# One comparison in place of seven for a group's one-hot matrices, with the seven units innermost

## The chip, the cores and the metric

The kernel runs on one core of one Trainium2 chip. The metric is the device time of one execution in microseconds (us); less is better.

## The reference, cut to what matters

There are 12,500 nodes with 64 features and 200,000 edges, sorted by `dst`. Two blocks are computed, each with a residual. Block 0 is two mean-aggregating convolutions, block 1 sends a small network's output along each edge and averages it by `src`:

```python
def _sage_conv(x, src, dst, Wl, Wr, b):
    agg = jax.ops.segment_sum(x[src], dst, num_segments=N)
    cnt = jax.ops.segment_sum(jnp.ones((src.shape[0],), x.dtype), dst, num_segments=N)
    mean = agg / jnp.maximum(cnt, 1.0)[:, None]
    return mean @ Wl.T + b + x @ Wr.T
...
inp = jnp.concatenate([n_embed[senders], n_embed[receivers], e_embed], axis=-1)
h = jax.nn.relu(inp @ W1 + b1)
msg = h @ W2 + b2
return _segment_mean(msg, senders, n_embed.shape[0])
```

The gathers `x[src]` and the sums over edges are what the change touches. The kernel does both with matrix products against one-hot matrices.

## The kernel before, in words

**Tiling.** The edges are cut into 53 blocks (`NB`) of 3,840. Within a block the first convolution sorts the edges by window of the source node: there are 49 windows (`SRC_WINDOWS`) of 256 nodes (`SW`), and each window gets a unit of 128 slots, one edge to a slot. So a block has 49 units of 128 edges, taken in 7 groups (`NG`) of 7 units (`GU`). Slots that overflow are redone later in a part that does nothing with these inputs. All passes below run over the same 53 x 7 groups.

**The three passes over the blocks.** `conv(..., sorting=True)` is the first convolution and also does the sorting (`Sorting`), `conv(..., sorting=False)` is the second convolution, and `sum_edges` is the edge network. In a trace their names begin with conv and edge; the first convolution ends at about 1,990 us, the second lies between 2,095 and 2,952 us, the edge pass between 3,050 and 5,330 us. Small projections lie between them.

**One group in a convolution.** VectorE (DVE) makes `hot_t` (L962, two instructions of 128x896): for each of the two halves of a window a one-hot of the node number over the slots, with nodes in the partitions. TensorE (PE) multiplies it with the node features (L841, 14 products of 192 columns: three bfloat16 parts of each feature), which gathers the rows of the slots. ScalarE (ACT) copies them to `rows` (L917). VectorE also makes `hot_d` (L970, the line that is changed): slots in the partitions, 7 units of 256 destination numbers, one instruction of 128x256 per unit, which compares the constant row `nodes_b` (1 to 256) with the destination number of the slot in `dst_of`. TensorE loads each half of a unit as weights and adds the rows up by destination (L854, 14 products of 192 or 193 columns). `hot_t` and `hot_d` have two buffers each, so VectorE may be up to two groups ahead (its waits on `expanded` and `reduced`).

**What the first convolution has besides.** VectorE's order in a block is fixed: group 1, `members` (L602, 128x1470), the sums of the block before (L976 to L980), group 2, `earlier_tiles` (L695), group 3, `add` (L989), then `choose` (L704, L707, ten of L713) behind each of the groups 3, 4 and 5, then group 6 and group 0 of the next block. The first `choose` needs TensorE's ranks, which TensorE reaches when it has worked on group 2. GpSimd (POOL) multiplies the member matrix with node numbers (L614, two instructions in a block).

**The edge pass.** It goes in slots, 7 to a block, and 5 of the 7 also carry `products`. In a slot TensorE does, in this order: `turn` (L1181) and `products` (L1192, L1199), `sum_up` (L1226: for each unit and half, three products of 64 or 65 columns with weights from `hot`, 42 in all) for the group two slots back, and `expand` (L1211, 42 products of 64 columns). VectorE does: `hot_t` (L1356), `hot_b` (L1333, in five slots), `rest_of_first` (L1367), `make_hot` (L1376, the other line that is changed: 7 instructions of 128x256), `third_part` (L1380), `add_edges` (L1363, waits for `expand`), `add_sums` (L1388, waits for `sum_up`). ScalarE makes the bfloat16 parts between L1363, L1367 and L1380. GpSimd issues the scatter of the block's rows to the buffer `sorted_edges` in device memory, 30 indirect DMAs per block (L1162), each once ScalarE has put its rows into `rows` (L1264). ScalarE in turn overwrites such a buffer only when the scatter of the block before has landed (L1263), and the groups of a block are read back (L1137) when all its scatters have landed.

The source and destination numbers reach `src_of` and `dst_of` through one ScalarE copy per block (L1291, L925), as float32. `nodes_b` is made once (L413).

## Time and profile before

| | |
|---|---|
| median of 3 runs | 5400.67 us (5376.95 to 5444.05) |
| the profiled execution: time, span | 5376.02 us, 5374.2 us |
| granted TensorE clock over the span | 0.911 |
| VectorE busy | 4826.3 us (90%), 15,413 instructions |
| TensorE products busy | 4229.1 us (79%), 70,672 instructions |
| TensorE weight loads busy | 3993.4 us (74%) |
| ScalarE busy | 2106.4 us (39%) |
| GpSimd busy | 2058.5 us (38%), 1,718 instructions |
| L970 (7 per group, two passes) | 5,194 instructions, 1084.6 us busy, 281 ns mean |
| L1376 (7 per group, one pass) | 2,597 instructions, 544.3 us busy, 298 ns mean |

The busy shares are means over passes with different limits, so each pass has to be read by itself. A duration in the profile is that of one instruction from its first to its last step. On VectorE the next instruction begins some 0.1 us before the one ahead of it has ended, so a chain of instructions takes less than the sum of durations; what counts for a chain is the distance from start to start. GpSimd's low share over the span hides that nearly all of its work lies in the edge pass.

### The profile page before, as it was taken

How to read it: one execution, taken by the hardware profiler on the slowest of the kernel's cores; microseconds unless marked ns; L12 is line 12 of the kernel's file. 1: busy time of each engine (PE TensorE's matmuls, PEld its weight loads, DVE VectorE, ACT ScalarE, POOL GpSimd, SP SyncE). 2: the span in 40 equal slices, each digit the busy share in tenths (PEclk: the TensorE clock that was granted, in tenths of full speed). 3: DMA queues.
4: the chain of work that ended last, by engine and by line, in shares of the span. 5: the costliest groups of instructions: out<-in, count | busy, mean ns of one | idle time of the engine just before them, and what ended most of it. 6: DMA issues, size and time to landing. Idle time of an engine off the chain costs nothing. (4 is left out here: it accounts for less than half of the span.)

```text
span 5374.2 us, 190977 instructions
## 1 busy us (share of the span) xinstructions
PE 4229.1 (79%) x70672; PEld 3993.4 (74%) x70672; DVE 4826.3 (90%) x15413; ACT 2106.4 (39%) x4806; POOL 2058.5 (38%) x1718
## 2 busy tenths in 40 slices
PE   1677777777777778999999578888888888888886
PEld 1566666666666667999999468888888888888886
DVE  4899999999999988999999679898898888989897
ACT  2333333333333345777777332222222222222222
POOL 0111111111111101000000277777777777777772
PEclk9788888889999897999999789999898988999998
DMA  2111111111111113333332244554444544455442
GB/s 54 35 49 48 46 48 47 48 48 46 48 47 47 46 37 110 97 96 97 96 97 82 76 145 146 165 162 145 145 146 155 167 149 145 144 164 165 145 134 75
DMA packets 399525, 529.77 MB, mean 99 GB/s; under 512 B 115479, under 2 KB 372687, under 8 KB 398724
## 3 DMA queue, kind: packets, MB, share of 16 engines
q1 hardware_dynamic: 346628, 469.76, 28.1%
q0 software_dynamic: 50880, 51.30, 3.2%
q8 instruction: 429, 7.03, 0.5%
q14 instruction: 162, 1.33, 0.1%
q10 hardware_dynamic: 1426, 0.35, 0.0%
HBM read 453.98 MB, written 67.20 MB: 97 GB/s over the span
## 5 line engine op out<-in xcount | busy, mean ns | idle before, releaser
L1162 POOL DMA_INDIRECT sorted_edges<-edge_rows,edge_index x1590 | 1727.3, 1086 | 573.0 <-issue 480.0
L917 ACT CAST conv_rows<-conv_rows_ps 128x384 bf16<-128x384 f32 (+1 forms) x2968 | 1305.6, 440 | 1360.1 <-PE conv_rows_ps L841 1342.3
L841 PE MATMUL conv_rows_ps<-parts,conv_hot_t 128*128 128x192 bf16 x10388 | 1405.2, 254 | 470.6 <-DVE conv_hot_t L962 470.6
L854 PE MATMUL conv_sums<-conv_rows,conv_hot_d 128*128 128x193 bf16 (+1 forms) x10388 | 1397.3, 253 | 2.0 <-DVE conv_hot_d L970 2.0
L841 PEld LDWEIGHTS conv_rows_ps<-parts,conv_hot_t 128*128 128x128 bf16 x10388 | 905.3, 100 | 568.4 <-issue 462.2
L970 DVE TENSOR_SCALAR conv_hot_d<-nodes_b,conv_dst_of 128x256 bf16<-128x256 bf16 x5194 | 1084.6, 281 | 34.6 <-PE conv_sums L854 3.3
L854 PEld LDWEIGHTS conv_sums<-conv_rows,conv_hot_d 128*128 128x128 bf16 x10388 | 942.2, 101 | 8.5 <-DVE conv_hot_d L970 2.2
L962 DVE TENSOR_SCALAR conv_hot_t<-conv_slot_row,node_of 128x896 bf16<-128x896 bf16 x1484 | 832.3, 603 | 11.6 <-POOL acc L816 4.4
L1226 PE MATMUL edge_sums<-edge_parts,edge_hot 128*128 128x64 bf16 (+1 forms) x15582 | 599.3, 200 | 286.7 <-DVE acc L1388 270.6
L1226 PEld LDWEIGHTS edge_sums<-edge_parts,edge_hot 128*128 128x128 bf16 x15582 | 557.5, 102 | 304.3 <-DVE acc L1388 233.5
L614 POOL TENSOR_TENSOR conv_planes<-conv_member,src_no 128x1470 bf16<-128x1470 bf16 x53 | 140.1, 2643 | 1464.9 <-DVE conv_member L602 1464.9
L1211 PE MATMUL edge_a_ps<-parts,edge_hot_t 128*128 128x64 bf16 x15582 | 562.6, 199 | 10.6 <-DVE edge_hot_t L1356 9.2
L1376 DVE TENSOR_SCALAR edge_hot<-nodes_b,edge_src_of 128x256 bf16<-128x256 bf16 x2597 | 544.3, 298 | 0.0
L1211 PEld LDWEIGHTS edge_a_ps<-parts,edge_hot_t 128*128 128x128 bf16 x15582 | 527.9, 102 | 11.0 <-DVE edge_hot_t L1356 9.3
L1275 ACT CAST edge_parts<-edge_left 128x448 bf16<-128x448 f32 x371 | 212.0, 571 | 619.6 <-DVE edge_left L1367 595.9
L1271 ACT ACTIVATE edge_parts<-edge_total 128x448 bf16<-128x448 f32 x371 | 216.9, 585 | 590.6 <-DVE edge_total L1363 587.6
L1388 DVE TENSOR_TENSOR acc<-acc,edge_sums 128x455 f32<-128x455 f32 x742 | 430.8, 625 | 0.5 <-PE edge_sums L1226 0.5
L1192 PE MATMUL edge_rows_ps<-edge_attr_w,edge_attr_t 128*128 128x64 f32 x3180 | 421.7, 287 | 9.6 <-ACT edge_attr_t L1256 7.8
L1192 PEld LDWEIGHTS edge_rows_ps<-edge_attr_w,edge_attr_t 128*128 128x128 f32 x3180 | 415.1, 208 | 11.0 <-ACT edge_attr_t L1256 8.5
L1363 DVE TENSOR_TENSOR edge_total<-edge_a_ps,edge_edges 128x448 f32<-128x448 f32 x371 | 231.1, 623 | 144.2 <-PE edge_a_ps L1211 141.6
L1590 POOL TENSOR_TENSOR own_part<-acc,inv_count 128x896 f32<-128x896 f32 x7 | 15.8, 2288 | 892.1 <-issue 892.1
L1199 PE MATMUL edge_rows_ps<-edge_b_win,edge_hot_b 128*128 128x64 bf16 x9540 | 347.9, 198 | 6.6 <-issue 6.3
(162 smaller groups left out, 4330.8 us busy)
## 6 DMA issues: line engine op xcount, KB each, us to landing
conv_slot_row<-slot_rows SPq DMA_DIRECT2D x742, 224.0 KB, 3.1
edge_slot_row<-slot_rows SPq DMA_DIRECT2D x371, 224.0 KB
edge_edges<-sorted_edges SPq DMA_DIRECT2D x371, 224.0 KB
edge_dst_row<-dst_rows SPq DMA_DIRECT2D x265, 192.0 KB
edge_attr<-in_edge_attr SPq DMA_DIRECT2D x260, 192.0 KB
sorted_edges<-edge_rows,edge_index POOLq DMA_INDIRECT x1590
edge_b_win<-b_table SPq DMA_DIRECT2D x53, 96.0 KB
sorted_edges<-conv_zero SPq DMA_DIRECT2D x8, 632.0 KB, 6.1
```

What stands on the lines that cost most here:

```text
L841: mm = pe.matmul(rows_ps[i % 2][:, at:at + PARTS * D], hot_t[(h + g) % 2][:, v, u * P:(u + 1) * P], k.parts[:, 2 * (GU * g + u) + v].rearr ...
L854: mm = pe.matmul(sums[h][:, v * wide_cols:(v + 1) * wide_cols], hot_d[(h + g) % 2][:, u, v * P:(v + 1) * P], rows[i % 4][:, u - u0, 0:wide ...
L917: act.copy(rows[i % 4][:, 0:n, 0:PARTS * D], rows_ps[i % 2][:, 0:n * PARTS * D].rearrange("p (u d) -> p u d", u=n)).then_inc(copied, 1)
L962: last = dve.tensor_scalar(hot_t[hot][:, v, :], slot_row[g][:], k.node_of[:, v:v + 1], None, ALU.is_equal)
L970: last = dve.tensor_scalar(hot_d[hot][:, u, :], k.nodes_b[:], dst_of[h][:, GU * g + u:GU * g + u + 1], None, ALU.is_equal)
L1162: pool.indirect_dma_start(k.sorted, bass.IndirectOffsetOnAxis(ap=index[h][0:used, at:at + 1], axis=0), rows[j][0:used, t, :], None).then_i ...
L1192: pe.matmul(rows_ps[to][:, t, :], attr_t[to][:, t // 2, :], k.edge_attr_w[:, t % 2, :], start=(t == 0), stop=False, skip_group_check=True)
L1199: mm = pe.matmul(rows_ps[to][:, t, :], hot_b[to][:, v, t * P:(t + 1) * P], b_win[h][:, v, i * D:(i + 1) * D], start=False, stop=(t == ET - ...
L1211: mm = pe.matmul(a_ps[at][:, u, :], hot_t[at][:, v, u * P:(u + 1) * P], k.parts[:, 2 * (GU * j + u) + v, i, :], start=(v == 0 and i == 0), ...
L1226: mm = pe.matmul(to[:, 0:n], hot[at][:, u, v * P:(v + 1) * P], parts[at][:, u, i, 0:n], start=(i == 0), stop=(i == PARTS - 1), skip_group_ ...
L1376: dve.tensor_scalar(hot[at][:, u, :], k.nodes_b[:], src_of[h][:, GU * g + u:GU * g + u + 1], None, ALU.is_equal)
L1388: dve.tensor_tensor(part, part, sums[half][:, 0:GU * D1].rearrange("p (w d) -> p w d", d=D1), ALU.add).then_inc(added, 1)
```

## The change

The seven comparisons of a group become one two-tensor comparison, in the convolutions' `hot_d` and the edge pass's `hot`. Its first operand is `nodes_b`, now [128, 256, 7] with each node number seven times in a row; its second is the seven numbers of the group, read again for each of the 256 nodes; its result is [128, 256, 7] with the seven units innermost. All three are bfloat16 and advance by one element at the innermost level; for that `dst_of` and `src_of` are now bfloat16. The element count is as before, 1,792 per partition and group. TensorE takes the weights of one unit out of it with a step of seven elements (14 bytes), where they lay side by side before; the number, shape and order of its products stay. `nodes_b` is made by one instruction of 1,792 elements per partition where it had 256. The comparison waits for the same semaphores as the first of the seven did, and signals as the last did.

```diff
+def same_number(dve, k, hot, number, g):
+    return dve.tensor_tensor(hot[:], k.nodes_b[:], wide(number[:, GU * g:GU * (g + 1)], 1, [P, SW, GU]), ALU.is_equal)
...
-    k.iota_b, k.nodes_b = sb("iota_b", [P, P], BF16), sb("nodes_b", [P, SW], BF16)
+    k.iota_b, k.nodes_b = sb("iota_b", [P, P], BF16), sb("nodes_b", [P, SW, GU], BF16)
...
-                dve.tensor_scalar(k.nodes_b[:], k.iota[:], 1.0, None, ALU.add)
+                dve.tensor_scalar(k.nodes_b[:], wide(k.iota[:], 2, [P, SW, GU]), 1.0, None, ALU.add)
...
-... pair(o.tmp, "hot_d", [P, GU, SW], BF16)
+... pair(o.tmp, "hot_d", [P, SW, GU], BF16)
-        dst_of = pair(o.tmp, "dst_of", [P, SRC_WINDOWS])
+        dst_of = pair(o.tmp, "dst_of", [P, SRC_WINDOWS], BF16)
...
-                        mm = pe.matmul(sums[h][...], hot_d[(h + g) % 2][:, u, v * P:(v + 1) * P], rows[i % 4][...],
+                        mm = pe.matmul(sums[h][...], hot_d[(h + g) % 2][:, v * P:(v + 1) * P, u], rows[i % 4][...],
...
-                for u in range(GU):
-                    last = dve.tensor_scalar(hot_d[hot][:, u, :], k.nodes_b[:], dst_of[h][:, GU * g + u:GU * g + u + 1], None, ALU.is_equal)
-                last.then_inc(hot_d_made, 1)
+                same_number(dve, k, hot_d[hot], dst_of[h], g).then_inc(hot_d_made, 1)
...
-... pair(o.tmp, "hot", [P, GU, SW], BF16)
+... pair(o.tmp, "hot", [P, SW, GU], BF16)
-        src_of = pair(o.tmp, "src_of", [P, SRC_WINDOWS])
+        src_of = pair(o.tmp, "src_of", [P, SRC_WINDOWS], BF16)
...
-                        mm = pe.matmul(to[:, 0:n], hot[at][:, u, v * P:(v + 1) * P], parts[at][:, u, i, 0:n], ...)
+                        mm = pe.matmul(to[:, 0:n], hot[at][:, v * P:(v + 1) * P, u], parts[at][:, u, i, 0:n], ...)
...
-                for u in range(GU):
-                    dve.tensor_scalar(hot[at][:, u, :], k.nodes_b[:], src_of[h][:, GU * g + u:GU * g + u + 1], None, ALU.is_equal)
+                same_number(dve, k, hot[at], src_of[h], g)
```

## Rows read from the trace of the kernel before

**Rows 1.** Three stretches: start:end and length, busy us (instructions), granted clock, DMA share, GB/s.

```profile
300.00:1700.00 1400.00, 1013.88 (x10947) 868.84 (x10947) 1354.24 (x4471) 520.41 (x1353) 220.71 (x82) 0.90 0.16 47
2100.00:2900.00 800.00, 800.00 (x9616) 799.32 (x9614) 775.23 (x3173) 592.22 (x1394) 0.00 (x0) 1.00 0.32 97
3152.00:5276.00 2124.00, 1760.57 (x42690) 1738.76 (x42686) 1889.93 (x5542) 610.84 (x1263) 1658.96 (x1526) 0.91 0.48 151
```

**Rows 2.** Order of time, VectorE, first convolution: start, us, line, xcount, [idle before].

```profile
1207.99 0.67 DVE L704 TENSOR_TENSOR conv_chosen<-conv_rank_ps,conv_member 128x490 bf16<-128x490 f32 x1 [0.41 <-PE conv_rank_ps L638]
...
1228.90 1.69 DVE L602 TENSOR_TENSOR conv_member<-iota_b,src_window 128x1470 bf16<-128x1470 bf16 x1
...
1263.05 1.69 DVE L602 TENSOR_TENSOR conv_member<-iota_b,src_window 128x1470 bf16<-128x1470 bf16 x1
```

**Rows 3.** Order of time, VectorE, second convolution.

```profile
2500.85 1.46 DVE L970 TENSOR_SCALAR conv_hot_d<-nodes_b,conv_dst_of 128x256 bf16<-128x256 bf16 x7
...
2502.22 0.81 DVE L962 TENSOR_SCALAR conv_hot_t<-conv_slot_row,node_of 128x896 bf16<-128x896 bf16 x2
```

**Rows 4.** GpSimd's group from 3152 to 5276 us: xcount, busy us, mean ns, idle before.

```profile
L1162 POOL DMA_INDIRECT sorted_edges<-edge_rows,edge_index x1526 | 1659.6, 1088 | 465.3 <-issue 461.1 <-ACT edge_rows L1264 4.3
```

**Rows 5.** The list of waits, whole span: who waited for whom, us, times, longest.

```profile
ACT edge_rows L1264 <- DMA sorted_edges<-edge_rows,edge_index: 243.5, 93, 6.0
```

**Rows 6.** Order of time, VectorE, edge pass.

```profile
4503.97 0.64 DVE L1367 SCALAR_TENSOR_TENSOR edge_left<-edge_total,edge_parts 128x448 f32<-128x448 f32 x1
4504.50 1.47 DVE L1376 TENSOR_SCALAR edge_hot<-nodes_b,edge_src_of 128x256 bf16<-128x256 bf16 x7
4505.87 0.64 DVE L1380 TENSOR_TENSOR edge_parts<-edge_left,edge_parts 128x448 bf16<-128x448 f32 x1
4506.41 0.64 DVE L1363 TENSOR_TENSOR edge_total<-edge_a_ps,edge_edges 128x448 f32<-128x448 f32 x1
...
4537.43 1.47 DVE L1376 TENSOR_SCALAR edge_hot<-nodes_b,edge_src_of 128x256 bf16<-128x256 bf16 x7
4538.82 0.61 DVE L1380 TENSOR_TENSOR edge_parts<-edge_left,edge_parts 128x448 bf16<-128x448 f32 x1
```

**Rows 7.** Order of time, GpSimd, the same stretch.

```profile
4502.88 0.97 POOL L1162 DMA_INDIRECT sorted_edges<-edge_rows,edge_index  x1 [0.30 <-issue]
4504.16 1.29 POOL L1162 DMA_INDIRECT sorted_edges<-edge_rows,edge_index  x1 [0.31 <-issue]
4505.75 1.60 POOL L1162 DMA_INDIRECT sorted_edges<-edge_rows,edge_index  x1 [0.30 <-issue]
...
4537.45 0.97 POOL L1162 DMA_INDIRECT sorted_edges<-edge_rows,edge_index  x1 [0.31 <-issue]
4538.72 1.02 POOL L1162 DMA_INDIRECT sorted_edges<-edge_rows,edge_index  x1 [0.30 <-issue]
```

**Rows 8.** VectorE's groups by shape, whole span: xcount, busy us, mean ns, idle before.

```profile
L1356 DVE TENSOR_SCALAR edge_hot_t<-edge_slot_row,node_of 128x896 bf16<-128x896 bf16 x742 | 307.1, 458 | 42.6 <-issue 42.5
...
L602 DVE TENSOR_TENSOR conv_member<-iota_b,src_window 128x1470 bf16<-128x1470 bf16 x53 | 89.3, 1684 | 4.4 <-POOL acc L816 4.3
...
L1626 DVE COPY edge_out_stage<-acc 128x455 f32 x10 | 3.9, 392 | 0.0
```

**Rows 9.** Order of time, TensorE's weight loads, edge pass.

```profile
4502.86 1.37 PEld L1226 LDWEIGHTS edge_sums<-edge_parts,edge_hot 128*128 128x128 bf16 x42 [1.55 <-DVE acc L1388]
...
4505.67 1.42 PEld L1192 LDWEIGHTS edge_rows_ps<-edge_attr_w,edge_attr_t 128*128 128x128 f32 x12
```

**Rows 10.** The same in the setup: transposes of numbers that lie 120 bytes apart.

```profile
64.43 2.17 PEld L369 LDWEIGHTS setup_ids_ps<-ident,acc 53*128 53x128 f32 x18 [14.85 <-POOL acc L347]
```

**Rows 11.** Order of time, TensorE's products, edge pass.

```profile
4513.48 1.48 PE L1226 MATMUL edge_sums<-edge_parts,edge_hot 128*128 128x65 bf16 x42
...
4518.71 1.49 PE L1226 MATMUL edge_sums<-edge_parts,edge_hot 128*128 128x65 bf16 x42
```

More of the change, by code:

```diff
@@ L747, in conv @@
         s = Sorting(k, o) if sorting else None
-        slot_row, hot_t, hot_d = several(NG, o.tmp, "slot_row", [P, GU * P], BF16), pair(o.tmp, "hot_t", [P, 2, GU * P], BF16), pair(o.tmp, "hot_d", [P, GU, SW], BF16)
+        slot_row, hot_t, hot_d = several(NG, o.tmp, "slot_row", [P, GU * P], BF16), pair(o.tmp, "hot_t", [P, 2, GU * P], BF16), pair(o.tmp, "hot_d", [P, SW, GU], BF16)
         rows = several(4, o.tmp, "rows", [P, 2, PARTS * D + 2], BF16)
-        dst_of = pair(o.tmp, "dst_of", [P, SRC_WINDOWS])
+        dst_of = pair(o.tmp, "dst_of", [P, SRC_WINDOWS], BF16)
         block_sum, moved_to = o.tmp("block_sum", [P, 2, D1]), o.tmp("moved_to", [P, SW])
@@ L853, in reduce @@
                     for v in range(2):
-                        mm = pe.matmul(sums[h][:, v * wide_cols:(v + 1) * wide_cols], hot_d[(h + g) % 2][:, u, v * P:(v + 1) * P], rows[i % 4][:, u - u0, 0:wide_cols],
+                        mm = pe.matmul(sums[h][:, v * wide_cols:(v + 1) * wide_cols], hot_d[(h + g) % 2][:, v * P:(v + 1) * P, u], rows[i % 4][:, u - u0, 0:wide_cols],
                                        start=(i == 0 and u == 0 and v == 0), stop=(i == BS - 1 and u == u1 - 1), skip_group_check=True)
@@ L1036, in sum_edges @@
         edges, slot_row = several(NG, o.tmp, "edges", [P, GU, D]), several(NG, o.tmp, "slot_row", [P, GU * P], BF16)
-        hot_t, hot = pair(o.tmp, "hot_t", [P, 2, GU * P], BF16), pair(o.tmp, "hot", [P, GU, SW], BF16)
+        hot_t, hot = pair(o.tmp, "hot_t", [P, 2, GU * P], BF16), pair(o.tmp, "hot", [P, SW, GU], BF16)
         total, left = pair(o.tmp, "total", [P, GU, D]), pair(o.tmp, "left", [P, GU, D])
         parts = pair(o.tmp, "parts", [P, GU, PARTS, D1], BF16)
-        src_of = pair(o.tmp, "src_of", [P, SRC_WINDOWS])
+        src_of = pair(o.tmp, "src_of", [P, SRC_WINDOWS], BF16)
         attr_ps, rows_ps = pair(o.psum, "attr_ps", [P, 4, P]), pair(o.psum, "rows_ps", [P, CH, D])
@@ L1225, in sum_up @@
                         n = D1 if i == 0 else D
-                        mm = pe.matmul(to[:, 0:n], hot[at][:, u, v * P:(v + 1) * P], parts[at][:, u, i, 0:n], start=(i == 0), stop=(i == PARTS - 1), skip_group_check=True)
+                        mm = pe.matmul(to[:, 0:n], hot[at][:, v * P:(v + 1) * P, u], parts[at][:, u, i, 0:n], start=(i == 0), stop=(i == PARTS - 1), skip_group_check=True)
                     if w % GU == GU - 1:
```

## The prediction

> **What bounds the kernel now.** I read the busy time by stretch first, because VectorE's 90% over the span is a mean over three passes [rows 1]. In the first convolution VectorE is busy 1354 of 1400 us and TensorE 1014: VectorE bounds. In the second TensorE has no gap at the full clock, 9616 products in 800 us or 83.2 ns for one of 192 columns: TensorE bounds, and VectorE's 775 us lie beside it. In the edge pass nobody looks full: VectorE 1890 of 2124 us, TensorE 1761, GpSimd 1659.
>
> The order of time gives the periods. A block of the first convolution lasts from one L602 to the next, 34.1 us [rows 2]; in it the first `choose` (L704) already waits 0.41 us for TensorE. Seven comparisons take 1.37 us from the first to the next instruction's start, though their durations add to 1.97 [rows 3]: only 1.37 can be saved.
>
> The edge pass needs the view by group. GpSimd's 1659.6 us busy and 465.3 us between its instructions make up the whole 2124, and 461.1 of the latter are "issue", 0.30 us behind each of 1526 instructions; it waited 4.3 us for rows [rows 4]. So **GpSimd's scatters bound the edge pass**: 30 times 1.39 us is 41.7 us a block. The list of waits agrees: ScalarE waits 243.5 us for a scatter to free its buffer [rows 5], and through it TensorE and VectorE wait.
>
> Why a scatter takes 1.09 us in the mean is seen where the two engines lie side by side [rows 6, 7]. Undisturbed it takes 0.97. The one begun at 4504.16 takes 0.32 more: L1367, whose two operands both lie in the on-chip buffer, ends 0.45 us after that start, so the scatter wants something 0.13 us after its start and gets it as L1367 ends. The one at 4505.75 meets the end of the seven comparisons and then waits for all of L1380, again with two such operands, 0.63 us. The one at 4537.45 runs its whole length beside comparisons and takes 0.97; the one at 4502.88, beside L1388 (one operand is TensorE's result), also 0.97. So a short comparison costs a scatter nothing, a two-operand instruction costs it what is left of it. The floor of a block is 30 times (0.97 + 0.30) = 38.1 us, and today's waits are 3.6 us.
>
> The Trainium skill (SBUF — State Buffer, the section on two separate sides) says that VectorE with two SBUF inputs takes a port pair that GpSimd shares, against a GpSimd instruction that reads SBUF, and that the loser is fully blocked. The rows on L1367 and L1380 agree. By that rule the new comparison, two SBUF inputs in one long instruction, does it too.
>
> **The change, part by part.**
>
> Length of the new comparison: the trace has no two-operand instruction with all operands of two bytes and a step of one. From above it is bounded by L602, 1470 elements in 1.68 us, of which one operand stands still at the innermost level; with 0.15 us of that fixed it is 1.04 ns an element, so 2.02 us for 1792. From below by L1356, one operand: 896 in 0.46 us against 0.28 for 256 (the mean in the table), 0.28 ns an element, 0.71 us [rows 8]. L1626, float32 with one operand, needs about 0.53 ns an element. So with one operand, two-byte elements halve the price of four-byte ones. I take the same halving from L602's 1.04, 0.52 ns, and get 1.09 us, 1.00 from start to start (L1380 to L1363 are 0.54 apart for a duration of 0.64 [rows 6]). That saves 0.37 us a group; the ends are -0.75 and +0.56.
>
> The skill (Vector Engine (DVE) Microarchitecture Reference, 5.1) says that two sources run at two elements a cycle if all are two-byte with a step of one, also where one row is read again and again. By it the time would be the same 1.09 us; no row here shows it.
>
> First convolution: 7 x 0.37 = 2.6 us a block. The first `choose` waits for TensorE already, and the groups 2 and 3 ahead of it give 0.74 us that it will wait more. So 1.85 to 2.6 us a block, 53 blocks: -98 to -137 us; I take **-110**.
>
> Second convolution: **0**. The 0.37 us lie beside TensorE's 2.31 us a group, since start to start VectorE needs 0.73 + 1.37. If that cover went, 0.37 x 371 = 137 us more would be saved.
>
> Strided weights: 42 loads in `sum_up` now start 31 ns apart, (1.37 - 0.10) / 41 [rows 9]. In float32, 12 loads of neighbours start 112 ns apart [rows 9], and 18 of numbers 120 bytes apart 115 ns [rows 10]. So a step alone costs nothing at the slow rate. For the fast rate the bounds are 31 and 115 ns. I take 31: the step made no difference in the only pair of rows that differs by it. In the convolutions a load hides behind 83 ns of product, in `sum_up` behind 29.
>
> Here the skill speaks against the change: SBUF — State Buffer says that each access to a new 16-byte line pays a penalty, and 14 bytes apart nearly each one is new. TensorE: Matmul & The Clock Gate (weight-path perf modes) on the other hand lets the fast load have such a step. Rows 10, with a new line each time, show no penalty, but not at the fast rate. By the first rule the load is a rival below; by the second it costs 0.
>
> Edge pass: VectorE's saving is off the bound and worth 0, except after the last scatter, some 14 groups, **-5**. What counts is GpSimd. L1367, the comparison and L1380 stand next to each other, and ScalarE's cast between them (0.57 us) ends inside the comparison. Today a scatter slips in between, at L1376. Then the three form a stretch of 0.54 + 1.00 + 0.64 = 2.18 us of two-operand work. Two prices:
> - a scatter never slips in at a seam. One comes every 1.27 us, so one is always caught and waits 2.18 - 0.64 = 1.54 in the mean, 10.8 us a block, with 0.7 of small waits at L1333 and L1356 11.5, against 3.6: +7.9.
> - it slips in at each seam. An instruction of length w costs w²/(2 x 1.27), the comparison 0.47 us a slot: +3.3 a block.
>
> At the seam into L1380 it failed at 4505.75 and passed at 4538.72 (1.02 us), at the seam behind L1367 it passed. Into a two-operand instruction, which both new seams are, failure is the likelier; I take three quarters: +6.75 us a block, 51 blocks with comparisons beside scatters, **+344 us**. A block is then 48.4 us; TensorE needs 5.23 us in five slots [rows 11] and less in two, VectorE about 34 us, so GpSimd stays the bound.
>
> Everything else: `nodes_b` is made over 1792 elements, at most **+2** once. The bfloat16 copies stay as short. No wait, product or DMA is added.
>
> **Sum**, against the profiled 5376: -110 + 0 - 5 + 344 + 2 = 5607. The median of the runs is 25 us above the profiled one, its lowest is the same; I say 5600. The forecast's own range is 5500 to 5690.
>
> **The rivals.**
>
> A. *Scatters don't mind the comparison* (the pair is released between short pieces, or the phase of the two engines settles in a gap). For: they settled in a fixed pattern before, most at 0.97. Against: L1380 and L1367 hold them to the last. Then the edge pass stays, 5376 - 113 = 5263; if the waits at L1380 vanish too, down to 5080. I take 5250: faster. It decides at a growth of 2.2 us a block (113/51); below that the change gains.
>
> B. *Scatters slip in at each seam*: +3.3 x 51 = +168, 5431, no change.
>
> C. *Strided weights load at the slow rate*, 115 ns. `sum_up` grows by 42 x 84 = 3.5 us a group; five slots of 8.8 and two of 7.6 make 59 us a block, +17.4 x 51 = +890, and the second convolution 98 x 32 ns x 53 = +166; with half the first one's gain 6380. Up to about 75 ns GpSimd's new block of 48.4 hides it. For: 31 ns is 4 times the rate that any strided row shows.
>
> D. *The comparison runs at L602's rate*, 2.02 us. First convolution +0.56 x 7 x 53 = +208; second, VectorE 2.66 a group plus 1 us a block, 19.6 against 16.2, +180; the stretch is 3.1 us, +12.5 x 51 = +640. Total 6400.
>
> **The numbers.** The forecast has 0.38, A 0.22, B 0.22, C 0.09, D 0.09. The range 5215 to 5700 takes the first three with their bounds, less the far ends. A difference of 2% (108 us) is what can be told from none. Faster is A, 0.22; same is B, 0.22; slower the rest, 0.56.
>
> **What would show it.** Step by step: one instruction of 1.09 us in place of L970's seven; L602 to L602 at 31.5 to 32.3 us; the second convolution still 83.2 ns a product; L1226's loads 31 ns apart; L1162's mean up from 1.09 to about 1.3 us, with values of 2 us and over beside the comparison, and still only 0.30 us between. I am wrong if L1162's mean stays (A), if its waits stop at the comparison's end (B), or if GpSimd shows gaps waiting for ScalarE (C).

## The result, and the profile after

The changed kernel takes 5622 us (median of 4 runs, 5614 to 5666) against 5415 for the kernel before (4 runs, 5377 to 5444): a ratio of 1.041, interval 1.036 to 1.046, slower. The profiled execution took 5617 us for a span of 5615.6, 241 us more than the one before. Lines of the changed kernel stand 3 to 6 further down; the new comparison is line 141 (`same_number`), the scatters are L1166, `sum_up`'s products L1230.

The three stretches after, against [rows 1]:

```profile
300.00:1700.00 1400.00, 1031.97 (x10962) 911.85 (x10963) 1291.26 (x2751) 522.37 (x1355) 220.80 (x82) 0.90 0.16 48
2100.00:2900.00 800.00, 800.00 (x9617) 799.44 (x9616) 700.26 (x1156) 594.26 (x1394) 0.00 (x0) 1.00 0.33 97
3152.00:5276.00 2124.00, 1868.26 (x38989) 1853.14 (x38990) 1674.06 (x3105) 560.92 (x1158) 1701.95 (x1386) 0.92 0.44 138
```

VectorE has less to do in each, and no stretch got more done by it: 10962 products in the first convolution against 10947, 9617 in the second against 9616, and in the edge pass 38989 against 42690. The loss lies in the third row, where TensorE and GpSimd are busier for less work.

GpSimd's group from 3152 to 5513 us, and one line of it over the whole span (duration in ns min/median/max, first and last start), against [rows 4]:

```profile
L1166 POOL DMA_INDIRECT sorted_edges<-edge_rows,edge_index x1545 | 1890.9, 1224 | 470.8 <-issue 469.2 <-ACT edge_rows L1268 1.5
...
L1166 POOL DMA_INDIRECT sorted_edges<-edge_rows,edge_index x1590: 846/972/3289, 3092.3 to 5512.1; - x199
```

The scatters still stand 0.30 us apart, wait 1.5 us for rows, and bound the pass as before; their mean went from 1088 to 1224 ns with the median where it was, so a few became long. From the first start to the last they take 2420 us; before it was 3064.5 to 5275.0, 2210.5. That is +209 us of the 241.

VectorE and GpSimd in the edge pass, against [rows 6, 7]; first VectorE:

```profile
4503.15 1.22 DVE L141 TENSOR_TENSOR edge_hot<-nodes_b,edge_src_of 128x1792 bf16<-128x1792 bf16 x1
4504.29 0.62 DVE L1383 TENSOR_TENSOR edge_parts<-edge_left,edge_parts 128x448 bf16<-128x448 f32 x1
...
4511.86 1.28 DVE L141 TENSOR_TENSOR edge_hot<-nodes_b,edge_src_of 128x1792 bf16<-128x1792 bf16 x1
...
4528.84 1.21 DVE L141 TENSOR_TENSOR edge_hot<-nodes_b,edge_src_of 128x1792 bf16<-128x1792 bf16 x1
4529.97 0.61 DVE L1383 TENSOR_TENSOR edge_parts<-edge_left,edge_parts 128x448 bf16<-128x448 f32 x1
```

and GpSimd:

```profile
4503.31 1.91 POOL L1166 DMA_INDIRECT sorted_edges<-edge_rows,edge_index  x1 [0.30 <-issue]
...
4511.89 0.97 POOL L1166 DMA_INDIRECT sorted_edges<-edge_rows,edge_index  x1 [0.30 <-issue]
...
4528.87 2.56 POOL L1166 DMA_INDIRECT sorted_edges<-edge_rows,edge_index  x1 [0.30 <-issue]
```

Take 0.13 us after a start as the moment when a scatter wants the shared path, as the prediction did. The one of 4503.31 wants it at 4503.44; L141 ends at 4504.37, 0.93 later, and the scatter is 0.94 longer than 0.97: it slipped in at the seam into L1383. The one of 4528.87 wants it at 4529.00; L1383 ends at 4530.58, 1.58 later, and it is 1.59 longer: it did not. The one of 4511.89 ran beside a comparison and took 0.97, and there the comparison took 1.28 instead of 1.21: that time VectorE seems to have waited. Held past a seam (the point where one two-operand instruction ends and the next begins), held up to a seam, not held: all three occur. Counted in the same way over the trace from 3300 to 5100 us, 195 scatters want the path while a comparison runs: 110 end with its end, 64 only with the end of L1383 behind it, and 21 take their 0.97 us. 27 of the stretch's 1175 scatters take over 3.2 us: they want it just as L1371 begins and are held through L1371, the comparison and L1383.

TensorE's weight loads and products, against [rows 9, 11]; first the loads:

```profile
4521.37 2.32 PEld L1230 LDWEIGHTS edge_sums<-edge_parts,edge_hot 128*128 128x128 bf16 x42
```

```profile
4521.40 2.40 PE L1230 MATMUL edge_sums<-edge_parts,edge_hot 128*128 128x65 bf16 x42
...
4527.56 2.41 PE L1230 MATMUL edge_sums<-edge_parts,edge_hot 128*128 128x65 bf16 x42
```

The 42 loads with a step of seven take 2.32 us where they took 1.37: (2.32 - 0.15) / 41 = 53 ns apart, not 31. TensorE's slot is 6.16 us against 5.23, and the one shown here has no gap in it.

The new comparison by shape, against [rows 8], and the waits of VectorE in the first convolution (300 to 1700 us), where before it waited 16.7 us at L704 and 3.0 at L962:

```profile
L141 DVE TENSOR_TENSOR conv_hot_d<-nodes_b,conv_dst_of 128x1792 bf16<-128x1792 bf16 x742 | 909.0, 1225 | 202.7 <-PE conv_sums L860 197.5
```

```profile
DVE conv_hot_d L141 <- PE conv_sums L860: 72.7, 63, 2.1
DVE conv_hot_t L968 <- PE conv_rows_ps L847: 8.6, 23, 0.4
```

It takes 1.22 us, not 1.09. VectorE's busy time fell by 63 us in this stretch, and its waits rose from 20 us to 82 (these two and 0.9 in small ones): all of the gain became waiting for TensorE.

One more thing lies in VectorE's busy time of this pass, before and after, and nothing above it uses it:

```profile
1195.39 5.09 DVE L968 TENSOR_SCALAR conv_hot_t<-conv_slot_row,node_of 128x896 bf16<-128x896 bf16 x2
```

```profile
1194.85 2.64 POOL L620 TENSOR_TENSOR conv_planes<-conv_member,src_no 128x1470 bf16<-128x1470 bf16 x1 [28.75 <-DVE conv_member L608]
1197.44 2.78 POOL L620 TENSOR_TENSOR conv_planes<-conv_member,dst_no 128x1470 bf16<-128x1470 bf16 x1
```

The two instructions of `hot_t` take 0.81 us in the other groups of a block. Beside GpSimd's two, once in each block, they take 5.09 and end 0.26 us after GpSimd's second one. So about 4.3 of a block's 34.1 us that the profile calls busy look like waiting for GpSimd; no run here took GpSimd's instructions away.

### The profile page after: what moved, and what is told of

Its sections match the earlier page's. It is cut to its first block and busy times, and to the rows that moved or that the text cites. A ratio compares the mean times of both kernels' runs of the same rounds, so it can differ in the third digit from the quotient of the medians.

```text
span 5615.6 us, 184299 instructions
## 1 busy us (share of the span) xinstructions
PE 4576.0 (81%) x70672; PEld 4370.7 (78%) x70672; DVE 4607.4 (82%) x8735; ACT 2111.8 (38%) x4806; POOL 2267.8 (40%) x1718
## 5 line engine op out<-in xcount | busy, mean ns | idle before, releaser
L1166 POOL DMA_INDIRECT sorted_edges<-edge_rows,edge_index x1590 | 1936.5, 1218 | 588.1 <-issue 482.6
L847 PE MATMUL conv_rows_ps<-parts,conv_hot_t 128*128 128x192 bf16 x10388 | 1422.8, 256 | 462.1 <-DVE conv_hot_t L968 462.1
L860 PE MATMUL conv_sums<-conv_rows,conv_hot_d 128*128 128x193 bf16 (+1 forms) x10388 | 1420.2, 256 | 1.9 <-DVE conv_hot_d L141 1.9
L1230 PE MATMUL edge_sums<-edge_parts,edge_hot 128*128 128x64 bf16 (+1 forms) x15582 | 898.1, 222 | 230.4 <-DVE acc L1391 226.6
L141 DVE TENSOR_TENSOR conv_hot_d<-nodes_b,conv_dst_of 128x1792 bf16<-128x1792 bf16 x742 | 909.0, 1225 | 202.7 <-PE conv_sums L860 197.5
L860 PEld LDWEIGHTS conv_sums<-conv_rows,conv_hot_d 128*128 128x128 bf16 x10388 | 1053.4, 134 | 7.8 <-DVE conv_hot_d L141 2.1
L1230 PEld LDWEIGHTS edge_sums<-edge_parts,edge_hot 128*128 128x128 bf16 x15582 | 862.2, 151 | 245.7 <-DVE acc L1391 196.6
L1215 PE MATMUL edge_a_ps<-parts,edge_hot_t 128*128 128x64 bf16 x15582 | 579.9, 201 | 9.0 <-DVE edge_hot_t L1360 9.0
L1215 PEld LDWEIGHTS edge_a_ps<-parts,edge_hot_t 128*128 128x128 bf16 x15582 | 550.6, 104 | 9.2 <-DVE edge_hot_t L1360 9.2
L141 DVE TENSOR_TENSOR edge_hot<-nodes_b,edge_src_of 128x1792 bf16<-128x1792 bf16 x371 | 452.1, 1218 | 0.0
L1279 ACT CAST edge_parts<-edge_left 128x448 bf16<-128x448 f32 x371 | 212.4, 572 | 580.1 <-DVE edge_left L1371 538.9
```

The lines of the kernel that those rows point to most:

```text
L141: return dve.tensor_tensor(hot[:], k.nodes_b[:], wide(number[:, GU * g:GU * (g + 1)], 1, [P, SW, GU]), ALU.is_equal)
L847: mm = pe.matmul(rows_ps[i % 2][:, at:at + PARTS * D], hot_t[(h + g) % 2][:, v, u * P:(u + 1) * P], k.parts[:, 2 * (GU * g + u) + v].rearr ...
L860: mm = pe.matmul(sums[h][:, v * wide_cols:(v + 1) * wide_cols], hot_d[(h + g) % 2][:, v * P:(v + 1) * P, u], rows[i % 4][:, u - u0, 0:wide ...
L1166: pool.indirect_dma_start(k.sorted, bass.IndirectOffsetOnAxis(ap=index[h][0:used, at:at + 1], axis=0), rows[j][0:used, t, :], None).then_i ...
L1215: mm = pe.matmul(a_ps[at][:, u, :], hot_t[at][:, v, u * P:(u + 1) * P], k.parts[:, 2 * (GU * j + u) + v, i, :], start=(v == 0 and i == 0), ...
L1230: mm = pe.matmul(to[:, 0:n], hot[at][:, v * P:(v + 1) * P, u], parts[at][:, u, i, 0:n], start=(i == 0), stop=(i == PARTS - 1), skip_group_ ...
```

## The experiments

Theory S is the prediction's: each two-operand comparison holds back scatters, which bound the edge pass. The main rival after the result was W: the stretched loads cost TensorE's time, and that is what is seen. In the table a block is 1800 us x 30 (20 where 20 are left) / scatters in the stretch from 3300 to 5100 us. Each row is one profiled execution; that of e1 was the slowest of its four (5615 us), that of e2 the fastest of its four (5532), so differences of less than about 1 us a block between rows say little.

| kernel | comparison in the edge pass, us | loads apart, ns | scatters a block | their mean, us | GpSimd waits for rows, us in 1800 | block, us |
|---|---|---|---|---|---|---|
| before | seven | 31 | 30 | 1.093 | 4 | 41.9 |
| changed | 1.22 | 53 | 30 | 1.228 | 2 | 46.0 |
| e1 comparison only | 1.22 | 31 | 30 | 1.206 | 0 | 45.3 |
| e2 step only | seven | 53 | 30 | 1.114 | 109 | 44.3 |
| e3 convolutions only | seven | 31 | 30 | 1.082 | 3 | 41.6 |
| e5 slow comparison | 2.02 | 53 | 30 | 1.317 | 1 | 48.6 |
| e6 four pieces | 4 x 0.42 | 53 | 30 | 1.184 | 3 | 44.6 |
| e7 comparison late | 1.22 | 53 | 30 | 1.141 | 189 | 47.0 |
| e8 half the nodes | 0.68 | 53 | 30 | 1.049 | 158 | 44.4 |
| e9 fewer scatters, before | seven | 31 | 20 | 1.067 | 576 | 40.3 |
| e12 fewer scatters, comparison only | 1.22 | 31 | 20 | 1.206 | 432 | 39.0 |
| e10 fewer scatters, changed | 1.22 | 53 | 20 | 1.132 | 646 | 44.3 |

**e1, the comparison alone.** The new comparison, but `sum_up` and the convolutions load their weights from neighbours in the tile.

```
-hot[at][:, v * P:(v + 1) * P, u]
+hot[at][:].rearrange("p s u -> p (s u)")[:, (2 * u + v) * P:(2 * u + v + 1) * P]
```

Expected: 

> The comparison of the changed kernel in both places, but TensorE loads its weights from neighbouring elements again (the wrong 128 of the tile, so the sums are wrong; number and shape of all instructions are those of the changed kernel). Theory S (scatters): the edge pass is bound by GpSimd's scatters, and what lengthens them is the comparison with two operands, not the weights: the block of the edge pass stays at 45 to 46.5 us, a scatter's mean at 1.20 to 1.24 us, the time at 5590 to 5640. Theory W (weights): the loads with a step of seven (52 ns apart in sum_up against 31) give five slots of a block 0.9 us more each, which is the whole growth: the block falls to 41.5 to 42.5 us and the time to 5380 to 5440. Both expect L1230's loads 31 ns apart. First convolution: a block of 34.1 us if the clock's pattern sets it, 33 us or less if the loads with a step kept VectorE's saving from showing.

Measured: 5575 us (5535 to 5615), ratio 1.026 [1.019, 1.033]: slower than before, though not clear of 2%. GpSimd's group from 3300 to 5100 us:

```profile
L1166 POOL DMA_INDIRECT sorted_edges<-edge_rows,edge_index x1193 | 1438.5, 1206 | 363.5 <-issue 363.5
```

With the loads as they were, the scatters' mean still rose by 113 ns, with no wait for rows at all. The comparison lengthens the scatters by itself. Of the 193 scatters that want the path while a comparison runs, 95 end with its end, 79 only with the end of L1383, and 19 are not held.

**e2, the step alone.** Seven comparisons as before, weights read with a step of seven.

```
-hot[at][:, u, v * P:(v + 1) * P]
+hot[at][:].rearrange("p u s -> p (u s)").rearrange("p (s u) -> p s u", u=GU)[:, v * P:(v + 1) * P, u]
```

Expected: 

> The other half alone: seven comparisons as in the kernel before, but TensorE takes its weights with a step of seven elements (the wrong ones of the tile, so the sums are wrong). Theory S: a scatter's mean stays at 1.07 to 1.11 us and the block at 41.5 to 42.5 us, since TensorE's longer slot (6.15 us) stays below what the scatters need; the time is 5370 to 5450. Theory W: block 45 to 46.5 us, time 5580 to 5640. Both expect L1226's loads about 52 ns apart.

Measured: 5566 us (5532 to 5596), ratio 1.029 [1.022, 1.035]: as much as e1. The same group, and below it VectorE in order of time:

```profile
L1162 POOL DMA_INDIRECT sorted_edges<-edge_rows,edge_index x1218 | 1356.2, 1114 | 445.2 <-issue 324.8 <-ACT edge_rows L1264 108.9 <-DMA edge_edges<-sorted_edges 9.6
```

```profile
4522.72 0.62 DVE L1363 TENSOR_TENSOR edge_total<-edge_a_ps,edge_edges 128x448 f32<-128x448 f32 x1 [0.63 <-PE edge_a_ps L1211]
...
4535.05 0.62 DVE L1363 TENSOR_TENSOR edge_total<-edge_a_ps,edge_edges 128x448 f32<-128x448 f32 x1 [0.63 <-PE edge_a_ps L1211]
```

Here the scatters barely lengthen; instead GpSimd waits 109 us for rows, and VectorE waits for TensorE in most slots, 0.63 us in those shown, which stand two slots of 6.16 us apart: TensorE's new slot. A different engine sets the end, by an amount that the medians can't tell from e1's (in the profiled executions the block grew by 2.4 us against e1's 3.3). The two parts do not add: alone +2.6% and +2.9%, together +4.1%.

**e3, the convolutions alone changed**, the edge pass as before.

```
-same_number(dve, k, hot[at], src_of[h], g)
+for u in range(GU):
+    dve.tensor_scalar(hot[at][:, u, :], k.nodes_e[:], src_of[h][:, GU * g + u:GU * g + u + 1], None, ALU.is_equal)
...
-mm = pe.matmul(to[:, 0:n], hot[at][:, v * P:(v + 1) * P, u], ...
+mm = pe.matmul(to[:, 0:n], hot[at][:, u, v * P:(v + 1) * P], ...
```

Expected: 

> The two convolutions as in the changed kernel, the edge pass as before. If the first convolution's block is set by something other than VectorE's work (34.13 us in both kernels), this runs as the kernel before, 5370 to 5440 us, and the whole loss lies in the edge pass. If the convolutions gained what I forecast, it would be 110 us faster than before.

Measured: 5403 us (5375 to 5424), ratio 0.997 [0.994, 1.001]. In the convolutions the change is worth nothing that can be measured, although VectorE is 92% busy in the first instead of 97%; the whole loss lies in the edge pass. Of the versions that do the whole work it is also the only one that does not lose to the kernel before, and it does not beat it.

**e4, a ladder**: in the convolutions, comparisons split into 1+6, 2+5 and 3+4 units, and one whole; in the edge pass seven comparisons, and weights with steps of 1 to 7 elements for the units 1 to 7 (so these sums are of other values).

```
+n = (7, 1, 2, 3, 6, 5, 7)[g]
+dve.tensor_tensor(hot[:, :, a:a + n], k.nodes_b[:, :, a:a + n], wide(number[:, ...], 1, [P, SW, n]), ALU.is_equal)
...
+hot[:].rearrange("p u s -> p (u s)")[:, 0:256 * step].rearrange("p (s u) -> p s u", u=step)[:, v * P:(v + 1) * P, 0]
```

Expected: 

> Two sizes measured for themselves. In the convolutions the comparison of a group is split in two by units, in rows of 1+6, 2+5, 3+4 and 7 units (the result is the same): if the engine takes two elements a tick only within a row of seven, rows of 5 and 6 cost the same (3 ticks a node, about 0.95 us) and 7 costs 4 ticks (1.22 us as found); if pairs ran over the row's end, 5 would be about 0.13 us shorter than 6, and 7 about 0.13 us longer than 6. In the edge pass (seven comparisons as before) the seven units' weights are loaded with steps of 1, 2, 3, 4, 5, 6 and 7 elements (the wrong ones, so the sums are wrong): if each new 16-byte line costs, the load grows with the step, from about 95 ns at 1 to 130 at 7; if only the loss of neighbourhood costs, steps 2 to 7 all take 130.

Measured, one run: 5661 us. TensorE's loads in order of time, six for each step from 1 (L178) to 7 (L202):

```profile
4604.42 0.25 PEld L178 LDWEIGHTS edge_sums<-edge_parts,edge_hot 128*128 128x128 bf16 x6
4604.60 0.26 PEld L182 LDWEIGHTS edge_sums<-edge_parts,edge_hot 128*128 128x128 bf16 x6
4604.79 0.26 PEld L186 LDWEIGHTS edge_sums<-edge_parts,edge_hot 128*128 128x128 bf16 x6
4604.98 0.28 PEld L190 LDWEIGHTS edge_sums<-edge_parts,edge_hot 128*128 128x128 bf16 x6
4605.18 0.32 PEld L194 LDWEIGHTS edge_sums<-edge_parts,edge_hot 128*128 128x128 bf16 x6
4605.40 0.37 PEld L198 LDWEIGHTS edge_sums<-edge_parts,edge_hot 128*128 128x128 bf16 x6
4605.68 0.42 PEld L202 LDWEIGHTS edge_sums<-edge_parts,edge_hot 128*128 128x128 bf16 x6
4606.00 0.18 PEld L1278 LDWEIGHTS edge_a_ps<-parts,edge_hot_t 128*128 128x128 bf16 x3
```

Up to a step of four a load comes every 30 to 33 ns (start to start, over six); then 37, 47 and 53. So the step is free where it is short, and neither end of the prediction's bounds, 31 and 115, was the price at seven.

VectorE in order of time, for the comparisons' lengths (L139 to L159 for 1 to 6 units of 256 elements):

```profile
1229.25 0.98 DVE L143 TENSOR_TENSOR conv_hot_d<-nodes_b,conv_dst_of 128x512 bf16<-128x512 bf16 x1
1229.96 1.20 DVE L155 TENSOR_TENSOR conv_hot_d<-nodes_b,conv_dst_of 128x1280 bf16<-128x1280 bf16 x1
1231.04 1.66 DVE L764 TENSOR_TENSOR conv_earlier<-conv_count_ps,before_b 30x1470 bf16<-30x1470 f32 x1
...
1233.33 1.10 DVE L147 TENSOR_TENSOR conv_hot_d<-nodes_b,conv_dst_of 128x768 bf16<-128x768 bf16 x1
1234.22 1.18 DVE L151 TENSOR_TENSOR conv_hot_d<-nodes_b,conv_dst_of 128x1024 bf16<-128x1024 bf16 x1
1235.25 0.34 DVE L1056 TENSOR_TENSOR acc<-acc,conv_slot_ps 128x195 f32 x1
```

From start to start 2 units take 0.71 us, 3 take 0.89, 4 take 1.03, 5 take 1.08; the whole of 7 takes 1.14 in the changed kernel. So the 256 short rows have a price of their own: per element the whole is the cheapest, 0.64 ns, and still not at 0.52. The longer way of making them (two instructions a group) brought a block of the first convolution to 37.6 us, and most of the run's loss.

**e5, a slower comparison**: the numbers in the edge pass stay float32.

```
-src_of = pair(o.tmp, "src_of", [P, SRC_WINDOWS], BF16)
+src_of = pair(o.tmp, "src_of", [P, SRC_WINDOWS])
```

Expected: 

> The changed kernel with the source numbers as float32 in the edge pass: the same comparison, but one element a tick, about 2.1 us instead of 1.22. VectorE needs 6.3 us a block more and stays below the scatters' time. Theory S: a scatter meets a stretch of two-operand work of about 3.1 us instead of 2.3 in each slot; its mean rises from 1.22 to 1.32 to 1.45 us, the block to 49 to 53 us, the time to 5780 to 6000. Theory W (growth from the weights, which are as in the changed kernel): time within 60 us of the changed kernel's 5622.

Measured: 5791 us (5771 to 5855), ratio 1.075 [1.065, 1.086]. The comparison takes 2.02 us. GpSimd's group from 3300 to 5100 us:

```profile
L1166 POOL DMA_INDIRECT sorted_edges<-edge_rows,edge_index x1110 | 1462.4, 1317 | 338.1 <-issue 337.5 <-ACT edge_rows L1268 0.6
```

0.80 us more a comparison adds 89 ns to the mean scatter, 2.7 us a block, again with no wait for rows. By S the scatters' waits grow with the comparison's length, and they do: 7.7 us a block above 0.97 a scatter at 1.22 us, 10.4 at 2.02, against 3.7 with seven short ones. The block, 48.6 us, is just below the 49 to 53 expected, and 6.7 above the kernel before, where the prediction's rival D priced a comparison of this length at 12.5.

**e6, four pieces** of 64 nodes.

```
+for a in range(0, SW, 64):
+    last = dve.tensor_tensor(hot[:, a:a + 64, :], k.nodes_b[:, a:a + 64, :], wide(number[:, GU * g:GU * (g + 1)], 1, [P, 64, GU]), ALU.is_equal)
```

Expected: 

> The changed kernel with the comparison in four pieces of 64 nodes (448 elements each, about 0.42 us, start to start 0.33). VectorE's work in a group rises by about 0.2 us. If a waiting scatter slips in at each seam, a caught one waits for a piece only: mean 1.10 to 1.15 us, time 5450 to 5530. If it seldom slips in between two two-operand instructions, nothing is gained: mean 1.20 to 1.26, time 5600 to 5660. Theory W: as the changed kernel.

Measured: 5591 us (5566 to 5622), ratio 1.036 [1.029, 1.044]. Three more seams take 44 ns from the mean scatter, though VectorE's two-operand time is longer. The waits were 6.4 us a block against 7.7: seams help, but far from each one lets a scatter through (of the 154 scatters that want the path while a piece runs, 40 end with that piece). Mean and time lie between the two cases expected. The block, 44.6 us, has come close to the bound that the loads set (e10, below). The convolutions have the four pieces too, and there the first one's block rose to 35.0 us in the mean (34.0 to 36.7), which is some of this run's time.

**e7, the comparison moved** behind `add_edges`, away from L1371 and L1383.

```
-make_hot(at, h if j else 1 - h, g, (h + j + 1) % 2)
...
 add_edges(b - LAG, j, (h + j) % 2)
+make_hot(b - LAG, h, j, (h + j) % 2)
```

Expected: 

> The changed kernel with the edge pass's comparison moved: made right behind L1367's addition (which reads TensorE's result and does not hold scatters) for the group that needs it a slot later, and followed by the two additions to acc, instead of between two two-operand instructions. The work is the same. Theory S: no stretch of two-operand work is longer than 1.2 us, a scatter's mean falls to 1.12 to 1.17 us and the time to 5470 to 5560. Theory W: as the changed kernel, 5600 to 5640, or slower, since the additions that TensorE waits for come 1.1 us later.

Measured: 5760 us (5722 to 5776), ratio 1.064 [1.056, 1.072]. The waits from 3300 to 5100 us:

```profile
POOL sorted_edges L1166 <- ACT edge_rows L1268: 188.5, 159, 9.3
PEld edge_sums L1230 <- DVE acc L1391: 191.3, 76, 2.6
DVE edge_parts L1383 <- ACT edge_parts L1279: 172.5, 264, 1.8
```

The scatters' mean fell to 1.14 us as S wants, but the comparison had covered ScalarE's cast (L1279) ahead of L1383, where VectorE now waits 172.5 us (3.8 in the changed kernel); the sums are added later, TensorE waits for that, and GpSimd for rows. Moved work uncovered a wait that cost more than it saved.

**e8, half the nodes**: the comparison made over 128 of the 256 nodes (the other half stays zero).

```
-dve.tensor_tensor(hot[:], k.nodes_b[:], ... [P, SW, GU]), ALU.is_equal)
+dve.tensor_tensor(hot[:, 0:P, :], k.nodes_b[:, 0:P, :], ... [P, P, GU]), ALU.is_equal)
```

Expected: 

> The changed kernel with only the first 128 of 256 nodes compared (half of each one-hot is left out, the sums are wrong): 0.68 us instead of 1.22, 3.8 us a block less work for VectorE in each pass. First convolution: if VectorE's work bounds it, the block falls from 34.1 to about 31 us; if the clock's pattern sets it, it stays at 34.1. Edge pass, theory S: a scatter's mean falls to 1.10 to 1.15 us, the block to 42 to 43.5 us. Theory W: the block stays at 45.7 us.

Measured, one run: 5384 us. The scatters' mean, 1.05 us, is below that of before, and yet the edge pass's block is 44.4 us: GpSimd waits 158 us for rows. With the comparison nearly out of the way, the loads' bound stands bare.

**e9, e10, e12: what lies under the scatters.** Four of the six scatters of each step are left, so the other rows stay where they were; on the kernel before (e9), the changed one (e10), and the comparison alone as in e1 (e12).

```
+FEW = 4
-for t in range(ET):
+for t in range(FEW):
...
-act.wait_ge(scattered[j], 16 * ET * b)
+act.wait_ge(scattered[j], 16 * FEW * b)
```

Expected of e9: 

> The kernel before with 4 of the 6 scatters of each step, so 20 of 30 in a block (the remaining rows stay where they were; nothing else is left out). It lays bare what lies under the scatters. Theory S (scatters bound the edge pass before, at 41.9 us a block; TensorE's slot of 5.23 us and VectorE come below it): the block falls until TensorE or VectorE stops it, to 35 to 38 us, and GpSimd shows waits for rows. If something else holds the block at 41.9 us, it stays within 1 us of that. The rest of the kernel is untouched.

Expected of e10: 

> The changed kernel with the same 20 of 30 scatters in a block. The question is whether the stretched weight loads (53 ns apart instead of 31) alone would have cost time. Theory W (the loads make TensorE's slot 6.15 us instead of 5.23, so a second bound stands close under the scatters): the block falls from 46.0 us only to 41 to 44 us, 4 to 7 us above the same kernel with the loads of before. Theory N (the loads hide as predicted, and what the run with seven comparisons and stretched loads lost was the scatters' phase): it falls to within 1.5 us of the block of e9_few_before.

Expected of e12: 

> The comparison as changed with weights loaded from neighbours (so these sums are of other values, as in e1), and 20 of 30 scatters in a block. It fills the last field of a table of the bound under the scatters: before 40.3 us a block, both parts of the change 44.2. Theory W (that bound rises through the stretched loads alone; the one comparison saves VectorE 0.2 us a group): 38.5 to 41 us a block. If the one comparison raises that bound too, by the way it stands beside the rest of VectorE's work, it is 42 to 44 us, and the loads are not what raised it.

Measured, one run each: 5310, 5579 and 5280 us. GpSimd's group from 3300 to 5100 us, of e9, of e10 and of e12:

```profile
L1163 POOL DMA_INDIRECT sorted_edges<-edge_rows,edge_index x893 | 952.6, 1067 | 847.8 <-ACT edge_rows L1265 576.2 <-issue 271.6
```

```profile
L1167 POOL DMA_INDIRECT sorted_edges<-edge_rows,edge_index x813 | 920.4, 1132 | 882.0 <-ACT edge_rows L1269 645.7 <-issue 202.8 <-DMA edge_edges<-sorted_edges 33.5
```

```profile
L1167 POOL DMA_INDIRECT sorted_edges<-edge_rows,edge_index x922 | 1111.8, 1206 | 684.9 <-ACT edge_rows L1269 432.4 <-issue 252.5
```

And the busy times of the same stretch, of e9, then of e10 (columns as in [rows 1]):

```profile
3300.00:5100.00 1800.00, 1528.99 (x37585) 1511.17 (x37581) 1648.96 (x4856) 533.50 (x1115) 952.39 (x893) 0.92 0.56 151
```

```profile
3300.00:5100.00 1800.00, 1628.55 (x34342) 1616.07 (x34340) 1459.16 (x2727) 487.02 (x1020) 920.43 (x813) 0.93 0.51 137
```

Under the scatters a block took 40.3 us before, not the 35 to 38 that e9 was expected to show: the scatters' bound was only 1.6 us above the next one. That this one is VectorE's is argued from its 92% busy, and e12 agrees: the comparison alone lowers it to 39.0, by 1.3 us, where it saves VectorE 7 x 0.23 = 1.6. With the stretched loads too it is 44.3, with TensorE 90% busy, and that is also the block of e2 and, within 0.1 us, of e8. W holds as a second bound: the loads raise it by 5.2 us a block. Why it is a little more than five times 0.93 us was not followed up.

**e11, three quarters**: the convolutions changed as in e3, their comparison over 192 of the 256 nodes.

```
+dve.tensor_tensor(hot[:, 0:192, :], k.nodes_b[:, 0:192, :], wide(number[:, GU * g:GU * (g + 1)], 1, [P, 192, GU]), ALU.is_equal)
```

Expected: 

> The convolutions changed, the edge pass as before, and the convolutions' comparison made over 192 of the 256 nodes (the other 64 stay zero, so their sums are left out): 0.85 us from start to start in place of 1.14. A block of the first convolution took 34.13 us with 1.37 us a group, 34.13 with 1.14, 30.73 with half the nodes (about 0.60). If VectorE's work were the bound in proportion, 7 x 0.29 us less gives 32.1 us here. If the block takes few values, with TensorE's clock falling again as soon as it has to wait longer, it is within 0.3 us of 34.13 or of 30.73. The edge pass stays at 41.7 us a block.

Measured, one run: 5442 us. The first convolution from 300 to 1700 us, of e3, e11 and e8 in turn:

```profile
300.00:1700.00 1400.00, 1027.65 (x10947) 908.11 (x10947) 1291.39 (x2748) 522.00 (x1353) 220.80 (x82) 0.90 0.16 47
```

```profile
300.00:1700.00 1400.00, 1080.51 (x10962) 937.89 (x10959) 1223.28 (x2748) 520.94 (x1354) 221.53 (x83) 0.85 0.17 47
```

```profile
300.00:1700.00 1400.00, 1066.15 (x12137) 942.79 (x12133) 1272.13 (x3051) 577.69 (x1500) 246.76 (x92) 0.94 0.18 53
```

VectorE's work went from 1354 us (before) to 1291 and 1223, and TensorE's products in 1400 us stayed at 10947 to 10962: 34.1 us a block each time. What e11 saved went into a lower granted clock, 0.85 instead of 0.90. Only at half the nodes did the block fall, and at once to 30.7 us with a clock of 0.94. So e11 bears out the second reading of the expectation. It is no general rule: in e6, with four pieces, blocks lay anywhere from 34.0 to 36.7 us, though VectorE's comparisons took no longer than the seven of before.

## Why the prediction was right, and where only by balance

The forecast was 5600 us and slower; the profiled execution took 5617. The mechanism held, but two of its terms were wrong by more than 100 us, with opposite signs. That the total came within 20 us is luck.

**The bound and the mechanism held.** GpSimd's scatters bound the edge pass before and after, and a long two-operand comparison holds them: e1 shows it without the loads, e5 by its length, and the single rows meet the ends of L141 and L1383 within 0.01 us. The statement of the Trainium skill (SBUF — State Buffer, two separate sides) that the loser is fully blocked agrees with these rows. The row of 4511.89 does not: scatter and comparison ran side by side there, and the comparison became only 0.07 us longer; no run here shows why.

**Its size was too large: +344 predicted, +209 measured** for both parts of the change together. The term that failed is the choice of three quarters between "never slips in" (+7.9 us a block) and "at each seam" (+3.3). e1 measures the comparison by itself: 1193 scatters in 1800 us against 1288, +3.3 us a block, rival B's price. It meets that price without B's mechanism: B has every scatter slip in at a seam, and 79 of 193 did not. So the agreement with B is chance. The scatters' waits in the changed kernel, 30 x (1.228 - 0.97) = 7.7 us a block, stand much nearer to B's 6.9 than to 11.5. In the changed kernel 64 scatters missed the seam into L1383 and 110 went at the comparison's end: a little over a third missed it, not three quarters. The one failure that the share was built on was misread. The scatter of 4505.75 wants the path at 4505.88, and by [rows 6] L1380 had begun at 4505.87: it met no seam and waited for the one instruction that was already running. The scatter of 4538.72 wants it at 4538.85, behind L1380's start at 4538.82, and was held for 0.05 us alone.

**First convolution: -110 predicted, 0 measured.** Two steps failed. The comparison takes 1.22 us, 1.14 from start to start, so it saves 0.23 us a group, not 0.37: L602's 1.04 ns an element was halved, but e4 shows that the price follows the short rows. The rule of the Trainium skill (Vector Engine (DVE) Microarchitecture Reference, 5.1) on two elements a cycle gives the same 1.09 us, an estimate, and the comparison with seven to a row does not meet it. And what it saved VectorE, 63 us in 1400, became waits for TensorE. These come from a place that the prediction did not look at: TensorE's products after a pause. In the changed kernel:

```profile
1220.18 0.50 PE L847 MATMUL conv_rows_ps<-parts,conv_hot_t 128*128 128x192 bf16 x4 [3.02 <-DVE conv_hot_t L968]
1220.52 0.72 PE L860 MATMUL conv_sums<-conv_rows,conv_hot_d 128*128 128x193 bf16 x4
1221.04 0.84 PE L847 MATMUL conv_rows_ps<-parts,conv_hot_t 128*128 128x192 bf16 x4
...
1224.61 0.49 PE L847 MATMUL conv_rows_ps<-parts,conv_hot_t 128*128 128x192 bf16 x4
```

and the granted clock of the two parts, in the third column from the right:

```profile
1220.20:1223.20 3.00, 3.00 (x22) 2.88 (x23) 2.66 (x4) 1.28 (x3) 0.00 (x0) 0.57 0.25 76
1223.80:1227.60 3.80, 3.80 (x51) 3.76 (x48) 2.44 (x4) 2.42 (x9) 0.00 (x0) 0.97 0.00 0
```

Behind a pause of 3.02 us TensorE runs mostly at 1.2 GHz, four products in 0.84 us, and later at 2.4 GHz, four in 0.49. VectorE then waits 0.34, 0.38 and 1.31 us for them, 2.03 us in this block, more than the 1.6 that it saved. In the kernel before, four products at the same place of a block took 0.49 to 0.50 us all along behind a pause of 3.28, at a granted clock of 1.00 from 1223.4 to 1226.4 us, so the pause alone does not decide it. In e11 nothing of the saving came back, in e8 3.4 us a block at once; why the clock settles so was not tried, and the cause of the 34.1 us stays open.

**Strided weights: 0 predicted.** That step failed. The loads are 53 ns apart, and hidden neither in TensorE's slot nor, alone, by the scatters: e2 is +2.9%. Rival C's mechanism is real at a quarter of its price, 22 ns a load and not 84. What remained true is that GpSimd's longer block hides most of it in the changed kernel: 46.0 us against e1's 45.3. The prediction put the floor beneath the scatters at TensorE's 5.23 us a slot and VectorE's 34 a block after the change; e12 shows 39.0 with the loads of before, and e9 40.3 for the kernel before, so there was nearly no room. That the fast load may have such a step, as the Trainium skill has it (TensorE: Matmul & The Clock Gate, weight-path perf modes), agrees with 53 ns, less than half of the slow 115, but it is not free as the prediction took it. The rule in the Trainium skill (SBUF — State Buffer, Specifications) that the full rate needs two accesses to each 16-byte line agrees with e4: up to four elements, 8 bytes, a load is nearly free, and from five on it costs more with each step.

**Second convolution: 0, and 0 measured**, 83.2 ns a product; there the longer loads are hidden behind the products, as said.

**Not predicted: +28 us ahead of the edge pass.** The scatters began at 3092.3 instead of 3064.5. In the small projections between the passes the granted clock was lower, here from 2000 to 2050 and from 2990 to 3060 us after the change:

```profile
2000.00:2050.00 50.00, 50.00 (x214) 41.60 (x213) 29.46 (x52) 19.44 (x31) 0.00 (x0) 0.50 0.00 0
2990.00:3060.00 70.00, 45.20 (x238) 38.21 (x238) 45.78 (x68) 25.16 (x38) 0.00 (x0) 0.60 0.17 44
```

Before it was 0.67 and 0.79. e3 had 0.50 in both and was no slower than before in its ratio. e9, whose convolutions are those of the kernel before, had 0.79 and 0.50, and its scatters began at 3091.2. So such a start needs no change in the convolutions; whether the change adds to it in the mean stays open.

The sum as it came out, against 5376: 0 for the convolutions, +209 for the scatters' run (of a block's 4.0 us e1 gives the comparison 3.3), +28 ahead of it and +4 behind it: 5617.

## What to carry to other kernels

An instruction that saves its own engine time can cost another engine more: before one long instruction replaces several short ones, look at which engine shares its operands' path and whether that one is the bound. Measure the bound under the bound, by taking work off the top one: here the next one was 1.6 us of 42 away, and a cost that "hides" has only so much room. Where an engine's busy time falls and the period stays, look at the granted clock and at the waits before counting a gain.

## What the hardware showed unexpectedly

- Bfloat16 weight loads of 128 columns with a step of 1, 2, 3, 4, 5, 6 and 7 elements come 30, 32, 32, 33, 37, 47 and 53 ns apart (start to start of six). The duration of one is 98 ns at a step of one and 152 at seven.
- A bfloat16 comparison of two operands over 256 rows costs 0.71 us for rows of 2 elements, 0.89 of 3, 1.03 of 4, 1.08 of 5 and 1.14 of 7.
- A scatter on GpSimd and a two-operand instruction on VectorE do not always keep one order: a scatter of 0.97 us ran beside a comparison that became 0.07 us longer, and others waited 0.93 or 1.58 us. Of 195 that met a comparison, 110 were released at its end, 64 only at the end of the two-operand instruction behind it.
- With VectorE's work cut by 5% and by 10%, the first convolution's block stayed at 34.1 us, and with half the comparison it was 30.7. In the ladder it was 37.6, and with four pieces 34.0 to 36.7. The granted clock went 0.90, 0.90, 0.85 and 0.94 for before, e3, e11 and e8.
